# Moving one pair's tail terms, one addition and four operand splits in a 2x2-block seven-product kernel

## The chip, the cores and the metric

One Trainium2 chip, one core. The time is that of the device, in microseconds, for one execution of the whole program. Engines are named as the profile names them: PE is TensorE's matmul, DVE is VectorE, ACT is ScalarE, POOL is GpSimd, SP is SyncE, which here only issues DMAs. Each engine works through its own queue strictly in the program's order; semaphores tie the queues together.

## What is computed

All in float32, on x of 8 sequences, 256 tokens and width 1024. First a gated feed-forward block (width 2752) with a rank-16 adapter per sequence, added to x; then a projection with a mixture of eight rank-16 experts, added again.

```python
def lora_add(base, inp, A, B):
    Ab = A[layer_idx][lora_indices]
    Bb = B[layer_idx][lora_indices]
    t = jnp.einsum('bri,bni->bnr', Ab, inp)
    return base + jnp.einsum('bor,bnr->bno', Bb, t) * SCALE
gate = lora_add(jnp.einsum('bnh,fh->bnf', x, W_gate), x, A_gate, B_gate)
up = lora_add(jnp.einsum('bnh,fh->bnf', x, W_up), x, A_up, B_up)
act = jax.nn.silu(gate) * up
down = lora_add(jnp.einsum('bnf,hf->bnh', act, W_down), act, A_down, B_down)
...
x = x + down
...
gates = jnp.sum(jax.nn.one_hot(topi, E, dtype=weights.dtype) * weights[..., None], axis=-2)
h = jnp.einsum('btd,erd->bter', x, A)
lora_out = jnp.einsum('bter,bte,eor->bto', h, gates, B)
x = x + jnp.einsum('btd,od->bto', x, W) + 2.0 * lora_out
```

## The kernel before

**Tiling.** The tokens are worked in two halves of 1024. In each half three stages follow: GATE (gate and up, 22 pairs of weight tiles; pair 0 holds the 64 leftover rows of gate and of up, and the adapters' first factors), DOWN (12 pairs in three groups of four, whose depths are 4, 4 and 3) and OUT (5 pairs; pair 0 holds the experts' first factors and the router). Every pair is a 2x2 block product made with seven products in place of eight, numbered 1, 2, 5, 6, 7, 4, 3 in the usual order. A product (p, j) multiplies one 128x512 weight block by operand j, a block of the activations. Operands 5, 6, 7 and 4 are differences of input blocks, made once per stage; products 1, 6, 7 and 4 of a pair share one PSUM bank and build on each other, with the intermediate value copied out in between.

**Float32 by three passes.** Each float32 factor is split into a rounded part (ScalarE, `xv_hi`, `wv_hi`) and a rest (VectorE, line 1360, `xv_lo`, `wv_lo`). A product is hi x hi, hi x lo and lo x hi for four k blocks: 12 matmuls of 128x512 (9 where the depth is 3). Weights lie in a ring of four (`WRING`), so at step n each engine prepares the weights of step n + 4 (`ahead`).

**The order.** `schedule(stage)` lists the steps of GATE and OUT by hand, `down_schedule()` those of DOWN; TensorE, ScalarE and VectorE each walk the same list (`ORDER`) and put their own work at each entry. A ("P", p, j) is a product, ("L", p, 11) and the like an adapter term, ("TAIL", 2, 0) four matmuls (`tail_terms`, line 956) that make the adapter term of the leftover tile row.

**What a step waits for.** `bank_free` holds the conditions on banks: product 1 of pair p waits for `a_read` of pair p - 2 (VectorE's `act0`, line 1369, has read that bank); product 6 for ScalarE's copy of the bank after product 1; product 7 for `u2_read`, the copy (`keep`, ACT line 1024, `xb<-chain`) after product 6; product 4 for the copy after 7. `tail_terms` waits for `b_read` of pair 1 and for `lb_split` to have counted the first two splits of the adapter's B rows. The second of these is `split_lb(half, 1)`: VectorE does it at ("L", 1, 12), behind `take_c`, `take_b`, `act0` and `take_d` of pair 1. One buffer, `lbw`, holds these rows, so the third set (`round_lb(half, 2)`) is rounded at TAIL's entry, once the tail's matmuls are through; the SP queue fetches it after `split_lb(half, 1)`.

**Pair 0's addition.** `take_v(half, st, p)` adds bank b to the copy made after product 6 (`v_read`). It stands at entry (p, 6), ahead of that entry's weight split. At (0, 6) VectorE then makes operand 4 (`x_sums`), ScalarE rounds it at (1, 6), VectorE splits it at (1, 6). ScalarE's `keep` of (0, 7) stands behind that rounding.

**DOWN.** `V_STEPS` says, for each group and operand, at which steps of DOWN its pieces are rounded by ScalarE; VectorE splits each piece one step later (`split_v`), behind that step's `evict` (line 1363, adds a bank into `xr`) and weight split. `DOWN`'s first steps are (0,1), (0,2), (1,1), (1,2), (0,5), (1,5), (0,6), (1,6), (0,7), (1,7), (0,4), (1,4), (0,3), (1,3): step 6 is (0,6), step 12 is (0,3). In `down_bank_free` product 7 waits for the eviction of 6, 4 for that of 7. The first product of a group with a new operand waits for all pieces of that operand (`down_v_ready`).

Of the kernel before, what the change touches and what calls it, by code (L numbers as in the profile page):

```python
# [11 lines left out]
TAIL = F - FULL * P  # L12
# [29 lines left out]
GATE, DOWN, OUT = 0, 1, 2  # L42
# [7 lines left out]
def schedule(stage):  # L50


    def products(*of):
        return [("P", p, j) for p, j in of]

    def terms(p, *of):
        return [("L", p, which) for which in of]

    if stage == GATE:
        at = products((0, 1), (0, 2), (1, 1), (1, 2), (0, 5), (1, 5), (0, 6), (1, 6), (0, 7)) + terms(0, 11, 22)  # L60
        at += products((1, 7), (0, 4)) + terms(0, 21)
        at += products((1, 4), (0, 3)) + terms(0, 12) + products((2, 1), (1, 3), (2, 2), (2, 5))
        at += terms(1, 11, 22, 21, 12) + products((2, 6), (3, 1), (2, 7)) + [("TAIL", 2, 0)] + products((3, 2))
        at += terms(2, 11, 22) + products((2, 4)) + terms(2, 21) + products((2, 3)) + terms(2, 12)
    else:
        at = products((0, 1), (1, 1), (0, 5), (1, 5), (0, 2), (1, 2), (0, 6), (1, 6), (0, 7)) + terms(0, 11, 22)
        at += products((1, 7), (0, 4)) + terms(0, 21)
        at += terms(1, 11, 22) + products((1, 4)) + terms(1, 21) + products((0, 3)) + terms(0, 12)
        at += products((2, 1)) + [("LOGITS", 1, 0)]
        at += products((1, 3)) + terms(1, 12) + products((2, 2), (2, 5)) + [("GATES", 2, 0)]  # L70
        at += products((2, 6), (2, 3)) + [("EXPERT", 2, 0)] + products((2, 7)) + [("EXPERT", 2, 1)] + products((2, 4))
        at += products((3, 1)) + terms(2, 11, 22, 12, 21) + products((3, 2))
    last = PAIRS[stage] - 1
    for p in range(3, last - (stage == GATE)):
        at += products((p, 5), (p, 6), (p + 1, 1), (p, 7)) + terms(p, 11) + products((p + 1, 2)) + terms(p, 22)
        at += products((p, 4)) + terms(p, 21) + products((p, 3)) + terms(p, 12)
    if stage == GATE:
        p, q = last - 1, last
        at += products((p, 5), (q, 1), (p, 6), (q, 2), (q, 5), (p, 7)) + terms(p, 11, 22) + products((q, 6), (p, 4))
        at += terms(p, 21) + products((q, 7), (p, 3)) + terms(p, 12) + products((q, 4), (q, 3))  # L80
        return at + terms(q, 11, 22, 21, 12)
    at += products((last, 5), (last, 6), (last, 3), (last, 7)) + terms(last, 11, 22, 12)
    return at + products((last, 4)) + terms(last, 21)
# [107 lines left out]
def earlier(p, j):  # L191
# [2 lines left out]
    return max((m for to, m in PIECE.values() if to == of and m < n), default=None)  # L194


V_STEPS = ({1: (-8, -7), 2: (-6, -5), 5: (-4, -3), 6: (-1, 0), 7: (1, 2), 4: (4, 5), 3: (7, 8)},
           {1: (19, 20), 2: (22, 23), 5: (24, 25), 6: (27, 28), 7: (29, 30), 4: (32, 33), 3: (35, 36)},
           {1: (47,), 2: (49,), 5: (51,), 6: (53,), 3: (55,), 7: (57,), 4: (60,)})
V_AT = {BEFORE[DOWN] + n: (g, j, i) for g, of in enumerate(V_STEPS) for j, ns in of.items() for i, n in enumerate(ns)}  # L200
V_PIECE = {V_AT[n]: m for m, n in enumerate(sorted(V_AT))}
# [7 lines left out]
def v_no(half, g, j):  # L209

    return len(V_PIECE) * half + max(V_PIECE[g, j, i] for i in range(len(V_STEPS[g][j]))) + 1

# [57 lines left out]
def pair_no(half, stage, p):  # L270
    return CHAIN_PAIRS * half + (PAIRS[GATE] if stage == OUT else 0) + p
# [30 lines left out]
def cond_resid_kernel(nc, x_t, w_gu, w_down, a_gu, b_gu, a_down, b_down, w_out, a_exp, b_exp, w_route,  # L302
                      adapter_of, language_of, identity, seq_scale, expert_no, out):
    with ExitStack() as ctx:
# [28 lines left out]
        def buf(s, f, c):  # L333
            return xb[:, s, f, c * CH:(c + 1) * CH]
# [106 lines left out]
        def bank_b(p):  # L441
            return ex[:, 0, :] if p in (1, PAIRS[GATE] - 1) else bc[:, 0, :]
# [915 lines left out]
        def _(dve):  # L1358
# [3 lines left out]
            def add(dst, one, other):  # L1362
                return nc.vector.tensor_tensor(dst, one, other, ALU.add)  # L1363
# [45 lines left out]
            def ahead(half, n):  # L1409

                if n + WRING < STEPS:
                    st = WAY[n + WRING][0]
                    split_step(half, st, n + WRING - BEFORE[st])
                if n - 1 in V_AT:
                    split_v(half, *V_AT[n - 1])
# [12 lines left out]
            def split_xs(half, st, j):  # L1428
                for i in range(4 if j in (1, 2) else 2):
                    split_x(half, st, j, i)  # L1430
# [34 lines left out]
            def x_sums(half, st, j):  # L1465
                for i in range(2):
                    x_sum(half, st, j, i)

            def take_v(half, st, p):
                g = pair_no(half, st, p)  # L1470
                x01 = buf(p % 2, 0, 1)
                dve.wait_ge(u2_read, g + 1)
                add(x01, x01, bank_b(p)).then_inc(v_read, 1)
# [37 lines left out]
            def take_d(half, st, p, dst=None):  # L1511
                g = pair_no(half, st, p)
                x01 = buf(p % 2, 0, 1)
                output_complete(dve, half, st, p, 12)
                dve.wait_ge(v_read, g + 1)
                if p == 0:
                    dve.wait_ge(v_ready, v_before(half, st) + VS)
                add(x01 if dst is None else dst, x01, bank_d).then_inc(d_read, 1)
# [204 lines left out]
            for half in range(HALVES):  # L1723
                for kind, p, j in ORDER[GATE]:
                    if kind == "P":
                        if (p, j) == (1, 6):
                            split_xs(half, GATE, SPLIT_AT[GATE][(p, j)])
                        if j == 6:
                            take_v(half, GATE, p)
                            if 2 < p < PAIRS[GATE] - 1 and p % 2:  # L1730
                                make_t(half, (p - 3) // 2, 6)
                        if (p, j) == (0, 3):
                            take_d(half, GATE, p, xr[:, 6, CH:NT])
                        if half or (p, j) != first[0]:
                            ahead(half, STEP[GATE][(p, j)])
                        if j == 5 and 2 < p < PAIRS[GATE] - 1:
                            act1(half, p - 1)
                            make_t(half, (p - 2) // 2 if p % 2 == 0 else (p - 3) // 2, 7 if p % 2 else 5)
                        if j == 6 and 2 < p < PAIRS[GATE] - 1 and p % 2:
                            make_t(half, (p - 3) // 2, 4)  # L1740
                        if (p, j) in SUM_AT[GATE]:
                            x_sums(half, GATE, SUM_AT[GATE][(p, j)])
                        if (p, j) in SPLIT_AT[GATE] and (p, j) != (1, 6):
                            split_xs(half, GATE, SPLIT_AT[GATE][(p, j)])
                        if (p, j) == (0, 3):
                            split_ranks(half)
                        if (p, j) == (2, 1):
                            split_lb(half, 0)
                        elif (p, j) == (2, 6):
                            act1(half, 1)  # L1750
                            make_t(half, 0, 5)
                        elif (p, j) == (3, 7):
                            dve.wait_ge(tail_silu, CHUNKS * (half + 1))
                            nc.vector.memset(xr[TAIL:2 * TAIL, 6, :], 0.0)
                            tail_product(half)
                        elif j == 5 and 3 <= p < PAIRS[GATE] - 1:
                            split_lb(half, p)
                    elif kind == "TAIL":
                        split_lb(half, 2)
                        add_tail(half)  # L1760
                    elif j == 11:
                        take_c(half, GATE, p, xr[:, 6, 0:CH] if p == 0 else None)
                    elif j == 22:
                        take_b(half, GATE, p)
                    elif j == 21 and p:
                        act0(half, p)
                    elif j == 12 and p:
                        take_d(half, GATE, p)
                        if p == PAIRS[GATE] - 2:
                            split_lb(half, p + 1)  # L1770
                        if p == 1:
                            split_lb(half, 1)
                for kind, p, j in ORDER[DOWN]:
                    if kind == "P":
                        at = STEP[DOWN][(p, j)]
# [37 lines left out]
                for kind, p, j in ORDER[OUT]:  # L1813
                    if kind == "P":
                        if (p, j) == (2, 6):
                            split_h(half)
                        if (p, j) == (1, 6):
                            split_xs(half, OUT, SPLIT_AT[OUT][(p, j)])
                        if j == 6:
                            take_v(half, OUT, p)  # L1820
                        ahead(half, BEFORE[OUT] + STEP[OUT][(p, j)])
                        if (p, j) in ((0, 1), (1, 1)):
# [110 lines left out]
```

## Time and profile before

| | |
|---|---|
| median of 3 runs | 1601.69 us (1601.62 to 1601.97) |
| the profiled execution's own time | 1601.73 us |
| its span | 1600.1 us |
| PE busy | 1578.2 us, 99% |
| DVE busy | 1167.2 us, 73% |
| ACT busy | 667.6 us, 42% |
| granted TensorE clock, mean | 0.999 of 2.4 GHz |

Times in the trace count from the start of the span. A busy share says how long an engine had an instruction in work; matmuls are pipelined, so their modelled ends overlap the next start, and idle time is best read from the starts. The releaser named behind an idle time is the work that ended last before it.

### The profile page before, as it was taken

The page shows a single profiled execution, that of the slowest core. Times are in us where ns is not written, and L with a number is a line of the kernel's source. Part 1 is how long each engine was busy: PE and PEld are TensorE (multiplying, and loading weights), DVE is VectorE, ACT ScalarE, POOL GpSimd, SP SyncE. Part 2 cuts the span into 40 slices and gives each one's busy share as a digit, 9 for nine tenths or more (in the row PEclk, how much of TensorE's full clock was granted, in tenths as well). Part 3 has the DMA queues.
Part 4 walks back from the last instruction along what each step waited for, and adds up shares of the span by engine and source line. Part 5 has one row for each costly group of instructions (what it writes and reads, how often), then busy time and mean ns, then how long its engine had stood idle before and what let it go on. Part 6 is the DMA issues. An engine that isn't in the chain of part 4 may idle for free. (4 is left out here: it accounts for less than half of the span.)

```text
span 1600.1 us, 19938 instructions
## 1 busy us (share of the span) xinstructions
PE 1578.2 (99%) x6904; PEld 1293.6 (81%) x6904; DVE 1167.2 (73%) x1810; ACT 667.6 (42%) x1096; POOL 142.4 (9%) x234
## 2 busy tenths in 40 slices
PE   6999999999999999999999999999999999999999
PEld 5788888888888888887888888888888788887787
DVE  7876666666688869788597666666666979688974
ACT  5643333333362425344365433333334524253532
POOL 4001000000001000000200000000000010000010
PEclk9999999999999999999999999999999999999999
DMA  6335333333364625224742343333335565333253
GB/s 201 103 113 211 109 109 109 109 109 109 116 224 170 237 73 178 92 93 154 140 103 78 109 175 109 109 109 109 109 109 181 189 211 179 106 123 132 79 128 71
DMA packets 99927, 211.01 MB, mean 132 GB/s; under 512 B 9811, under 2 KB 42835, under 8 KB 99827
## 3 DMA queue, kind: packets, MB, share of 16 engines
q1 hardware_dynamic: 79248, 147.48, 27.5%
q0 software_dynamic: 20576, 62.25, 12.5%
q8 instruction: 56, 0.92, 0.2%
q14 instruction: 45, 0.36, 0.1%
q10 hardware_dynamic: 2, 0.00, 0.0%
HBM read 152.54 MB, written 60.03 MB: 133 GB/s over the span
## 5 line engine op out<-in xcount | busy, mean ns | idle before, releaser
L1360 DVE TENSOR_TENSOR wv_lo<-stage,wv_hi 128x512 fp32r<-128x512 f32 (+1 forms) x312 | 210.4, 676 | 206.3 <-ACT wv_hi L1024 205.8
L922 PE MATMUL chain<-xv_hi,wv_hi 128*128 128x512 f32 x864 | 339.6, 393 | 12.6 <-DVE xv_lo L1360 6.1
L922 PE MATMUL chain<-xv_lo,wv_hi 128*128 128x512 f32 x864 | 337.5, 391 | 0.0
L922 PE MATMUL chain<-xv_hi,wv_lo 128*128 128x512 f32 x864 | 337.2, 390 | 0.0
L1024 ACT ACTIVATE wv_hi<-stage 128x512 fp32r<-128x512 f32 (+1 forms) x312 | 192.7, 619 | 339.5 <-PE cd L922 103.6
L1360 DVE TENSOR_TENSOR wv_lo<-sums,wv_hi 128x512 fp32r<-128x512 f32 (+1 forms) x234 | 158.3, 677 | 127.8 <-ACT wv_hi L1024 127.7
L1024 ACT ACTIVATE wv_hi<-sums 128x512 fp32r<-128x512 f32 (+1 forms) x234 | 144.5, 618 | 219.3 <-PE chain L874 65.2
L922 PEld LDWEIGHTS chain<-xv_hi,wv_hi 128*128 128x128 f32 x864 | 162.6, 188 | 52.1 <-ACT xb L1024 7.8
L1024 ACT ACTIVATE xb<-chain 128x512 f32<-128x512 f32 x171 | 101.7, 595 | 220.5 <-PE chain L922 116.9
L922 PEld LDWEIGHTS chain<-xv_hi,wv_lo 128*128 128x128 f32 x864 | 162.7, 188 | 34.4
L922 PEld LDWEIGHTS chain<-xv_lo,wv_hi 128*128 128x128 f32 x864 | 163.0, 189 | 33.8
L874 PE MATMUL chain<-xv_hi,wv_hi 128*128 128x512 f32 x352 | 138.0, 392 | 2.5 <-DVE xr L1363 2.5
L874 PE MATMUL chain<-xv_lo,wv_hi 128*128 128x512 f32 x352 | 137.1, 390 | 0.0
L874 PE MATMUL chain<-xv_hi,wv_lo 128*128 128x512 f32 x352 | 137.1, 389 | 0.0
L922 PE MATMUL cd<-xv_hi,wv_hi 128*128 128x512 f32 x320 | 125.5, 392 | 0.7 <-DVE xb L1363 0.4
L922 PE MATMUL cd<-xv_lo,wv_hi 128*128 128x512 f32 x320 | 124.9, 390 | 0.0
L922 PE MATMUL cd<-xv_hi,wv_lo 128*128 128x512 f32 x320 | 124.7, 390 | 0.0
L922 PE MATMUL bc<-xv_hi,wv_hi 128*128 128x512 f32 x304 | 119.3, 392 | 2.8 <-DVE xv_lo L1360 2.8
L922 PE MATMUL bc<-xv_lo,wv_hi 128*128 128x512 f32 x304 | 119.0, 392 | 0.0
L922 PE MATMUL bc<-xv_hi,wv_lo 128*128 128x512 f32 x304 | 119.0, 391 | 0.0
L1360 DVE TENSOR_TENSOR xv_lo<-xv_lo,xv_hi 128x1024 fp32r<-128x1024 f32 (+1 forms) x70 | 92.8, 1325 | 0.0
L588 POOL DMA_DIRECT2D act_dram<-xb x62 | 33.8, 545 | 629.1 <-DVE xb L1369 603.2
(151 smaller groups left out, 2500.1 us busy)
## 6 DMA issues: line engine op xcount, KB each, us to landing
stage<-w_gu SPq DMA_DIRECT2D x85, 512.0 KB, 4.4
xv_lo<-act_dram SPq DMA_DIRECT2D x28, 1024.0 KB, 6.9
act_dram<-xr POOLq DMA_DIRECT2D x92, 256.0 KB, 3.2
stage<-w_down SPq DMA_DIRECT2D x16, 1024.0 KB, 6.8
act_dram<-xb POOLq DMA_DIRECT2D x62, 256.0 KB, 2.3
xv_lo<-act_dram SPq DMA_DIRECT2D x14, 768.0 KB, 4.8
xb<-lb_dram SPq DMA_DIRECT2D x132, 64.0 KB, 4.4
xr<-x_t SPq DMA_DIRECT2D x32, 256.0 KB, 5.7
```

What stands on the lines that cost most here:

```text
L588: pool.dma_start(act_dram[half, i, REGION[j]], variant(j, i)).then_inc(stored[j], 16)
L874: mm = nc.tensor.matmul(bank_of(DOWN, p, j), wv[w][:, n % WRING, k * P:(k + 1) * P], x_operand(j, a, k), start=opens and k == 0 and (w, a) ...
L922: mm = nc.tensor.matmul(out_bank, wv[w][:, n % WRING, k * P:(k + 1) * P], x_operand(j, a, k), start=opens and first, stop=last, skip_group ...
L1024: return nc.scalar.activation(dst, src, ACT.Copy, **kw)
L1360: return nc.vector.tensor_tensor(dst, whole, high.bitcast(F32), ALU.subtract)
```

## The change

Three edits, all of order; no instruction is added or dropped.

```diff
-        at += terms(1, 11, 22, 21, 12) + products((2, 6), (3, 1), (2, 7)) + [("TAIL", 2, 0)] + products((3, 2))
+        at += terms(1, 11, 22, 21, 12) + products((2, 6)) + [("TAIL", 2, 0)] + products((2, 7), (3, 1), (3, 2))
...
-V_STEPS = ({1: (-8, -7), 2: (-6, -5), 5: (-4, -3), 6: (-1, 0), 7: (1, 2), 4: (4, 5), 3: (7, 8)},
+V_STEPS = ({1: (-8, -7), 2: (-6, -5), 5: (-4, -3), 6: (-1, 0), 7: (1, 2), 4: (5, 6), 3: (8, 9)},
...
                         if (p, j) == (1, 6):
                             split_xs(half, GATE, SPLIT_AT[GATE][(p, j)])
-                        if j == 6:
+                            take_v(half, GATE, 0)
+                        if j == 6 and p:
                             take_v(half, GATE, p)
```

The last edit stands a second time in VectorE's walk through OUT, with OUT in place of GATE. In GATE the four tail matmuls and product (2,7) come ahead of (3,1). Pair 0's addition moves from entry (0,6) to entry (1,6), behind the splits of operand 4. In group 0 of DOWN the pieces of operands 4 and 3 are rounded and split one step later.

TensorE's queue in GATE, from the last matmul of product (2,6) to the first of (3,2). `a_read` belongs to (3,1), `u2_read` to (2,7). Before:

```order
L922 MATMUL chain<-xv_hi,wv_lo 128x512
L922 MATMUL chain<-xv_hi,wv_hi 128x512 [waits w_ready,a_read]
...
L922 MATMUL chain<-xv_hi,wv_hi 128x512 [waits w_ready,u2_read]
...
L956 MATMUL ex<-ranks,lbw 128x512 [waits b_read,lb_split]
L956 MATMUL ex<-ranks,lbw 128x512 x3
L922 MATMUL cd<-xv_hi,wv_hi 128x512 [waits w_ready,c_read]
```

And now:

```order
L922 MATMUL chain<-xv_hi,wv_lo 128x512
L956 MATMUL ex<-ranks,lbw 128x512 [waits b_read,lb_split]
L956 MATMUL ex<-ranks,lbw 128x512 x3
L922 MATMUL chain<-xv_hi,wv_hi 128x512 [waits w_ready,u2_read]
...
L922 MATMUL chain<-xv_hi,wv_hi 128x512 [waits w_ready,a_read]
...
L922 MATMUL cd<-xv_hi,wv_hi 128x512 [waits w_ready,c_read]
```

The tail's four matmuls moved ahead of two products of twelve matmuls each, and these two changed places.

VectorE's queue in DOWN, steps 5 to 7: the lines with `xr<-xr` are the evictions of products (1,5), (0,6) and (1,6), the lines with `xv_lo` the pieces of operand 4. Before:

```order
L1363 TENSOR_TENSOR xr<-xr,cd 128x512 [waits acc_in3,product_done]
L1360 TENSOR_TENSOR wv_lo<-stage,wv_hi 128x512 [waits w_hi]
L1360 TENSOR_TENSOR xv_lo<-xv_lo,xv_hi 128x1024 [waits down_v_hi]
L1363 TENSOR_TENSOR xr<-xr,chain 128x512 [waits acc_in0,product_done]
L1360 TENSOR_TENSOR wv_lo<-stage,wv_hi 128x512 [waits w_hi]
L1366 TENSOR_TENSOR sums<-stage,sums 128x512 [waits stage_in0]
L1360 TENSOR_TENSOR xv_lo<-xv_lo,xv_hi 128x1024 [waits down_v_hi]
L1363 TENSOR_TENSOR xr<-xr,chain 128x512 [waits acc_in2,product_done]
```

And now:

```order
L1363 TENSOR_TENSOR xr<-xr,cd 128x512 [waits acc_in3,product_done]
L1360 TENSOR_TENSOR wv_lo<-stage,wv_hi 128x512 [waits w_hi]
L1363 TENSOR_TENSOR xr<-xr,chain 128x512 [waits acc_in0,product_done]
L1360 TENSOR_TENSOR wv_lo<-stage,wv_hi 128x512 [waits w_hi]
L1366 TENSOR_TENSOR sums<-stage,sums 128x512 [waits stage_in0]
L1360 TENSOR_TENSOR xv_lo<-xv_lo,xv_hi 128x1024 [waits down_v_hi]
L1363 TENSOR_TENSOR xr<-xr,chain 128x512 [waits acc_in2,product_done]
```

The eviction of (0,6) stands one split earlier, and each split of operand 4 one step later.

The same queue at steps 9 to 11, from the weight split of step 9 on; here `xv_lo` is the second piece of operand 3. Before:

```order
L1360 TENSOR_TENSOR wv_lo<-sums,wv_hi 128x512 [waits w_hi]
L1360 TENSOR_TENSOR xv_lo<-xv_lo,xv_hi 128x1024 [waits down_v_hi]
L1787 MEMSET ranks 128x4x64
L1788 MEMSET ranks 128x4x128
L1789 MEMSET xb 128x512
L1363 TENSOR_TENSOR xr<-xr,chain 128x512 [waits acc_in1,product_done]
L1360 TENSOR_TENSOR wv_lo<-stage,wv_hi 128x512 [waits w_hi]
L1363 TENSOR_TENSOR xr<-xr,chain 128x512 [waits acc_in3,product_done]
```

And now, where the `xv_lo` ahead of the memsets is the first piece and the other the second:

```order
L1360 TENSOR_TENSOR wv_lo<-sums,wv_hi 128x512 [waits w_hi]
L1360 TENSOR_TENSOR xv_lo<-xv_lo,xv_hi 128x1024 [waits down_v_hi]
L1788 MEMSET ranks 128x4x64
L1789 MEMSET ranks 128x4x128
L1790 MEMSET xb 128x512
L1363 TENSOR_TENSOR xr<-xr,chain 128x512 [waits acc_in1,product_done]
L1360 TENSOR_TENSOR wv_lo<-stage,wv_hi 128x512 [waits w_hi]
L1360 TENSOR_TENSOR xv_lo<-xv_lo,xv_hi 128x1024 [waits down_v_hi]
L1363 TENSOR_TENSOR xr<-xr,chain 128x512 [waits acc_in3,product_done]
```

The second piece moved behind three memsets, an eviction and a weight split.

## Rows read from the trace of the kernel before

**Rows 1.** The page's first part: busy us, share of span, instructions

```profile
PE 1578.2 (99%) x6904; PEld 1293.6 (81%) x6904; DVE 1167.2 (73%) x1810; ACT 667.6 (42%) x1096; POOL 142.4 (9%) x234
```

**Rows 2.** Waits of TensorE: us in total, times, longest us

```profile
PE chain L922 <- ACT xb L1024: 4.2, 4, 1.8
...
PE chain L874 <- DVE xr L1363: 2.5, 6, 0.6
...
PE chain L922 <- DVE xb L1369: 1.0, 2, 0.5
```

**Rows 3.** The chain of waits, one product in DOWN: start us, us, what

```profile
1284.42 2.72 PE bc L874 x12
```

**Rows 4.** Timeline, all engines, GATE, first half: start us, us, instruction [idle before]

```profile
68.61 0.39 PE L922 MATMUL chain<-xv_hi,wv_lo 128*128 128x512 f32 x1
...
69.52 0.50 PE L922 MATMUL chain<-xv_hi,wv_hi 128*128 128x512 f32 x1 [0.52 <-DVE xb L1369]
...
70.10 0.68 DVE L1360 TENSOR_TENSOR lbw<-xb,lbw 32x512 fp32r<-32x512 f32 x1
...
70.64 0.58 ACT L1024 ACTIVATE xb<-chain 128x512 f32<-128x512 f32 x1
```

**Rows 5.** Timeline of TensorE, a little later

```profile
75.13 1.09 PE L956 MATMUL ex<-ranks,lbw 96*128 96x512 f32 x4
76.06 0.40 PE L922 MATMUL cd<-xv_hi,wv_hi 128*128 128x512 f32 x1
...
78.88 0.73 PE L936 MATMUL bc<-ranks,lbw 96*128 96x512 f32 x2
```

**Rows 6.** Timeline, all engines, the same place in the second half

```profile
858.94 0.68 DVE L1360 TENSOR_TENSOR lbw<-xb,lbw 32x512 fp32r<-32x512 f32 x1
...
864.89 0.40 PE L922 MATMUL cd<-xv_hi,wv_hi 128*128 128x512 f32 x1
```

**Rows 7.** Timeline, all engines, DOWN steps 5 to 8, first half

```profile
482.34 1.22 DVE L1360 TENSOR_TENSOR xv_lo<-xv_lo,xv_hi 128x1024 fp32r<-128x1024 f32 x1
...
483.47 0.68 DVE L1363 TENSOR_TENSOR xr<-xr,chain 128x512 f32<-128x512 f32 x1
...
484.21 0.50 PE L874 MATMUL chain<-xv_hi,wv_hi 128*128 128x512 f32 x1 [0.58 <-DVE xr L1363]
```

**Rows 8.** Timeline, all engines, DOWN steps 9 to 12, first half

```profile
492.95 1.22 DVE L1360 TENSOR_TENSOR xv_lo<-xv_lo,xv_hi 128x1024 fp32r<-128x1024 f32 x1
...
495.44 0.39 PE L874 MATMUL bc<-xv_hi,wv_hi 128*128 128x512 f32 x1
495.44 0.63 DVE L1363 TENSOR_TENSOR xr<-xr,chain 128x512 f32<-128x512 f32 x1
...
496.58 0.69 DVE L1363 TENSOR_TENSOR xr<-xr,chain 128x512 f32<-128x512 f32 x1
```

**Rows 9.** Windows of VectorE: window, us, busy (instructions), PEclk, DMA share, GB/s

```profile
57.66:68.60 10.94, 10.76 (x15) 1.00 0.08 19
711.80:738.70 26.90, 26.64 (x36) 1.00 0.30 94
1500.60:1527.50 26.90, 26.64 (x36) 1.00 0.25 98
```

**Rows 10.** Timeline of TensorE, first matmul of (0,4) in OUT, first half

```profile
726.69 0.50 PE L922 MATMUL chain<-xv_hi,wv_hi 128*128 128x512 f32 x1 [0.81 <-ACT xb L1024]
```

**Rows 11.** Timeline, all engines, OUT: pair 0's `take_d`, then product (1,3)

```profile
738.07 0.67 DVE L1363 TENSOR_TENSOR xr<-xb,cd 128x512 f32<-128x512 f32 x1
...
738.79 0.50 PE L922 MATMUL cd<-xv_hi,wv_hi 128*128 128x512 f32 x1
```

**Rows 12.** Windows of TensorE, early in GATE, first half

```profile
21.20:24.70 3.50, 1.73 (x8) 1.00 0.95 286
24.70:28.10 3.40, 3.40 (x10) 0.51 0.57 208
```

**Rows 13.** All DMAs of the adapter's B rows, from issue to landing

```profile
DMA to landing us min/median/max: 1.7/4.5/8.6
```

More of the change, by code:

```diff
@@ L1818, in _ @@
                             split_xs(half, OUT, SPLIT_AT[OUT][(p, j)])
-                        if j == 6:
+                            take_v(half, OUT, 0)
+                        if j == 6 and p:
                             take_v(half, OUT, p)
```

## The prediction

> **What bounds the kernel now.** The page's first part comes first: TensorE is busy 1578.2 of 1600.1 us [rows 1], so an edit of order alone can win only what it waits, some 22 us with the start. The waits of TensorE come second, since they name the places [rows 2]: four waits on ScalarE's copies of a bank, 4.2 us; six on VectorE's evictions in DOWN, 2.5 us; two on `act0`, 1.0 us. The edits aim at all three kinds. What is left to ask is what each engine's queue looks like behind these places. The timeline shows that, and the windows of VectorE show whether it idles: from 57.66 to 68.60 it is busy 10.76 of 10.94 us, from 711.80 to 738.70 it is busy 26.64 of 26.90, and the same in the second half [rows 9]. In such a stretch VectorE is the bound. An exchange inside its queue finishes one thing earlier and another later, and TensorE gains only if nothing that was exchanged back is on its path. I use 2.72 us for a product [rows 3], and 0.06 us from the end of a VectorE instruction to the matmul that it releases: the eviction at 483.47 ends at 484.15, the matmul starts at 484.21 [rows 7]. A first matmul after a wait is 0.50 us long where others are 0.39, so each wait costs 0.11 us on top [rows 4, 7].
>
> **The tail between (2,6) and (2,7).** Removed is the wait of (3,1) for `act0`: the last matmul of (2,6) starts at 68.61, (3,1) only at 69.52, idle 0.52 us [rows 4]. Now the tail is next, and it needs `split_lb(half, 1)`. That is the VectorE instruction at 70.10, two places behind `act0` in the queue; it ends at 70.78 [rows 4]. So the tail can't start before 70.84, where (3,1) started at 69.52. TensorE is in order, so (2,7), (3,1) and (3,2) are queued behind it, though (3,1) has all it needs. The tail's four matmuls take 0.93 us (75.13 to 76.06) [rows 5], and 0.11 for the start: (2,7) at 71.88. Its own condition, the copy at 70.64, is met by 71.22 [rows 4], so taking away (3,1) as its cover costs nothing here. Two products later, at 77.32, comes (3,2), which stood at 76.06 [rows 5]: 1.26 us later. One thing comes back. Behind (3,2), the adapter term started at 78.88 where a product of 2.72 from 76.06 ends at 78.78 [rows 5]; it waited 0.10 for the third set of B rows, plus 0.11 for the start. That set is now rounded earlier, so 0.2 is saved. Net +1.06 in the first half. In the second half the split is at 858.94 to 859.62 [rows 6]: tail at 859.68, (2,7) at 860.72, (3,2) at 866.16 where it was 864.89 [rows 6], and 0.2 back: +1.07. Together **+2.13 us**.
>
> Who else is behind the new waits? ScalarE now waits at TAIL's entry for the fetch of the third set, with the copy of product (2,7) and the next weights behind it. VectorE waits for ScalarE in turn, ahead of its next weight splits. The fetch can be issued only once `split_lb(half, 1)` is done (70.78). The landing has a median of 4.5 us [rows 13], which gives 75.3 and a split near 76.6, ahead of the 80.04 at which the adapter term is due. I take nothing for it; its far end is a rival below.
>
> **Pair 0's addition.** Without it ahead of them, operand 4's differences start one 512-wide VectorE instruction earlier, 0.60 us at the pitch of such instructions in a full queue (496.58 less 495.44 holds two, 1.14) [rows 8]. ScalarE rounds sooner, and its copy behind that comes sooner; product (0,4), which waited 0.81 us at 726.69 [rows 10], starts 0.6 earlier, as does its like in the opening, among the four of [rows 2]. In OUT the next VectorE result that TensorE needs is pair 0's `take_d` at 738.07, ended 738.74, and (1,3) follows at 738.79 [rows 11]. All of VectorE's work ahead of that is the same sum as before, without idle time [rows 9], so `take_d` doesn't move and the 0.6 is waited again at (1,3). The same holds in the second half [rows 9], and in the opening, where VectorE has no slack from 57.66 until the split at 70.10 [rows 9]. Bounds: 0 and 3 x 0.6 = 1.8 us gained. I take **0**, since both joins were already waits on VectorE. In the second half's GATE the place has no wait before, and the addition's readers come several steps later: 0.
>
> **The pieces of operands 4 and 3.** In DOWN, (0,7) starts at 484.21 after 0.58 us of idle, on the eviction of (0,6), which stands behind the split at 482.34 [rows 7]. With the split behind it the eviction starts at 482.34 and ends at 483.02, before the 483.6 at which TensorE wants it: this wait goes. But operand 3's second piece was split at 492.95, ahead of three memsets, the eviction at 495.44 and a weight split [rows 8]. Now it is behind them. The queue is full, so with one split of 1.13 (483.47 less 482.34) [rows 7] fewer ahead of it the eviction starts at 494.31, eviction and weight split take 1.14 [rows 8], and the piece is split from 495.45 to 496.67. Product (0,3) is the first to use operand 3 and waits for both pieces: it starts at 496.73, where it started at 495.44 without a wait [rows 8]. With 0.11 for the start that is +1.40; whatever was gained at (0,7) is used up in waiting for it. The evictions that follow run in VectorE's slack. Both halves: **+2.80 us**. Lower bound per half: if the second piece came in time, (0,4) would still be held by the eviction of (0,7), for which VectorE's earlier sum is unchanged; about 0.3 would be gained, not the whole 0.58 and its start. Operand 4's second piece has the weight split, a sum and an eviction of time left, and costs nothing.
>
> **Sum.** 2.13 + 0 + 2.80 = 4.93 us on the profiled execution (1601.73), which is 0.04 above the median of 1601.69. Forecast 1606.6 us. Later waits in DOWN and OUT are measured from TensorE's own products, so they move with it and don't absorb the loss.
>
> **Rivals.** *The clock.* The granted clock was 0.51 over 24.70 to 28.10; TensorE had been busy only 1.73 of the 3.50 us before, and what follows 3.4 us at 1.2 in place of 2.4 GHz loses 1.7 us of work [rows 12]. There VectorE was the bound and hid it. The new wait at the tail is 69.00 to 70.84, 1.8 us, and as (2,6) ends 0.6 sooner in the first half, 2.4 there; nothing behind it would hide the slower stretch. One fall gives 1608.3, two 1610.0. Against it: TensorE is fed without a break on both sides, unlike at 24 us. The Trainium skill, "TensorE: Matmul & The Clock Gate", Part 1, says that the throttled clock is the default state and that activity releases it; by that rule a long wait of TensorE may be paid twice, and row and rule agree in direction. I give one fall 0.20, two or more 0.10.
>
> *Everything removed is won.* If no condition took the place of the removed ones, both waits for `act0` would go (1.0 and two starts, 1.2), the four 0.1s behind (0.4), the two at (0,7) (1.2 and starts, 1.4), and 1.8 from the additions: 4.8 us, 1596.9, faster. It decides by one point in each place: `split_lb(half, 1)` done when (2,6) ends (it was 70.78 against 69.00), and piece two of operand 3 split by 495. 0.04.
>
> *Operand 3 comes in time.* If VectorE gets a step ahead in DOWN, only the tail remains: +2.13 less 0.6, 1603.2. Against it is the full queue. 0.07. The mirror case, the tail without its wait and DOWN as computed, is +2.80 less 1.6, 1602.9: 0.03.
>
> *The additions' gain stays*: 1.2 less, 1605.4: 0.05. *ScalarE held by the fetch*: with the longest landing, 8.6 us [rows 13], it lands at 79.4, rounding and split (0.58 and 0.68, [rows 4]) end at 80.7 for a term due at 80.04, so +0.7 in each half, 1608.0: 0.03.
>
> **How the numbers follow.** The forecast has 0.48. With the clock cases, the additions' case and ScalarE's, 0.86 lies between 1604.9 and 1610.3; that is the range. A measurement of this kernel can tell about 0.2%, 3.2 us, from no change, so unchanged is 1598.5 to 1604.9: operand 3 in time and its mirror, 0.10. Faster 0.04, slower 0.86.
>
> **What would show it.** In the profile after: a wait of PE L956 (`ex<-ranks,lbw`) on DVE `lbw` L1360 of about 1.8 us in each half, somewhat more in the first, and none on DVE L1369; a wait of PE `bc` L874 on DVE `xv_lo` L1360 of about 1.4 us in each half and fewer on L1363 at (0,7); in OUT smaller waits at (0,4) and about 0.6 us more at (1,3); VectorE's and ScalarE's busy sums unchanged; a granted clock of 1.00 around the tail. Wrong would be the tail starting within 0.3 us of (2,6)'s end, (0,3) without a wait, or a stretch at half clock there.

## The result and the profile after

| | before | after |
|---|---|---|
| median | 1601.91 us (6 runs) | 1606.88 us (6 runs, 1606.20 to 1608.65) |
| ratio after / before | | 1.0035, 95% interval 1.0025 to 1.0045 |
| profiled execution, its own time | 1601.73 us | 1606.70 us |
| its span | 1600.1 us | 1605.0 us |

The change makes the kernel 5.0 us slower, where 4.9 were forecast from the trace. The page's first part after: the work is the same to 0.1% on TensorE, and 0.2% on ScalarE [rows 1].

```profile
PE 1578.2 (98%) x6904; PEld 1293.9 (81%) x6904; DVE 1166.7 (73%) x1810; ACT 669.0 (42%) x1096; POOL 142.0 (9%) x234
```

So the 5 us are waits. TensorE's waits after (us in total, times, longest), to be held beside [rows 2]:

```profile
PE ex L956 <- DVE lbw L1360: 3.7, 2, 1.9
PE bc L874 <- DVE xv_lo L1360: 3.0, 2, 1.5
...
PE chain L922 <- ACT xb L1024: 2.5, 4, 1.9
PE chain L874 <- DVE xr L1363: 2.2, 6, 0.5
PE cd L922 <- DVE xr L1363: 1.5, 2, 0.8
```

The waits on `act0` (DVE L1369) are gone, those on ScalarE's copies fell from 4.2 to 2.5. In their place stand two rows that before had no counterpart: the tail's matmuls on the split of the B rows, and `bc` in DOWN on a piece of an operand. The last row is pair 0's `take_d` in OUT; it was 0.2 before.

**The tail.** Timelines, all engines, first and second half, for [rows 4, 6]:

```profile
70.15 0.68 DVE L1360 TENSOR_TENSOR lbw<-xb,lbw 32x512 fp32r<-32x512 f32 x1
...
70.69 0.58 ACT L1024 ACTIVATE xb<-chain 128x512 f32<-128x512 f32 x1
...
70.89 1.20 PE L956 MATMUL ex<-ranks,lbw 96*128 96x512 f32 x4 [1.93 <-DVE lbw L1360]
```

```profile
861.41 0.68 DVE L1360 TENSOR_TENSOR lbw<-xb,lbw 32x512 fp32r<-32x512 f32 x1
...
862.15 1.20 PE L956 MATMUL ex<-ranks,lbw 96*128 96x512 f32 x4 [1.75 <-DVE lbw L1360]
```

The split ends at 70.83 and the tail's first matmul starts at 70.89. ScalarE's copy, which (2,7) needs, ends at 71.27, 0.65 us before (2,7) starts. TensorE's timeline goes on, for [rows 5]:

```profile
71.92 0.40 PE L922 MATMUL chain<-xv_hi,wv_hi 128*128 128x512 f32 x1
...
77.38 0.39 PE L922 MATMUL cd<-xv_hi,wv_hi 128*128 128x512 f32 x1
```

**DOWN.** Timeline, all engines, steps 6 to 12 of the first half, for [rows 7, 8]; the evictions are `xr<-xr,chain`:

```profile
483.40 0.68 DVE L1363 TENSOR_TENSOR xr<-xr,chain 128x512 f32<-128x512 f32 x1
...
490.61 0.50 PE L874 MATMUL chain<-xv_hi,wv_hi 128*128 128x512 f32 x1 [0.45 <-DVE xr L1363]
...
495.37 0.62 DVE L1363 TENSOR_TENSOR xr<-xr,chain 128x512 f32<-128x512 f32 x1
496.51 1.22 DVE L1360 TENSOR_TENSOR xv_lo<-xv_lo,xv_hi 128x1024 fp32r<-128x1024 f32 x1
...
497.87 0.47 PE L874 MATMUL bc<-xv_hi,wv_hi 128*128 128x512 f32 x1 [1.53 <-DVE xv_lo L1360]
```

Operand 3's second piece is split between two evictions, until 497.73, and (0,3) waits 1.53 us for it. The six waits on evictions in the table of waits are six still, since (0,4) now waits 0.45 us where (0,7) waited 0.58.

That VectorE's queue is full in this stretch too, as the prediction takes it, is shown by its window in the trace of before (window, us, busy, PEclk, DMA share, GB/s):

```profile
466.80:497.80 31.00, 30.80 (x45) 1.00 0.41 141
```

**OUT.** Timeline, all engines, for [rows 10, 11]:

```profile
728.59 0.50 PE L922 MATMUL chain<-xv_hi,wv_hi 128*128 128x512 f32 x1 [0.20 <-ACT xb L1024]
...
740.57 0.67 DVE L1363 TENSOR_TENSOR xr<-xb,cd 128x512 f32<-128x512 f32 x1
...
741.30 0.50 PE L922 MATMUL cd<-xv_hi,wv_hi 128*128 128x512 f32 x1 [0.76 <-DVE xr L1363]
```

The wait at (0,4) fell by 0.6, that at (1,3) rose by about as much.

How far TensorE is behind the trace of before, at a few starts (each is a start after less the start before):

| place | before | after | behind |
|---|---|---|---|
| GATE (0,4), first half | 45.76 | 45.23 | -0.53 |
| GATE, last matmul of (2,6), first half | 68.61 | 68.58 | -0.03 |
| GATE (3,2), first half | 76.06 | 77.38 | 1.32 |
| DOWN (0,1), first half | 461.70 | 462.76 | 1.06 |
| DOWN (0,3), first half | 495.44 | 497.87 | 2.43 |
| OUT (0,4), first half | 726.69 | 728.59 | 1.90 |
| OUT (1,3), first half | 738.79 | 741.30 | 2.51 |
| GATE, last matmul of (2,6), second half | 857.54 | 860.01 | 2.47 |
| GATE (3,2), second half | 864.89 | 868.64 | 3.75 |
| DOWN (0,1), second half | 1250.51 | 1254.04 | 3.53 |
| DOWN (0,3), second half | 1284.26 | 1289.15 | 4.89 |
| OUT (1,3), second half | 1527.61 | 1532.57 | 4.96 |

The -0.53 isn't the edit's gain as it stands; the wait at (0,4) fell by 0.62. The opening differs from execution to execution: at the last matmul of (2,6) in the first half e10 is 0.67 us ahead of the trace of before and e1 0.73 behind, and neither has the moved addition.

### The profile page after: what moved, and what is told of

The parts are those of the page before. It is cut to its first block and busy times, and to the rows that moved or that the text cites. A ratio compares the mean times of both kernels' runs of the same rounds, so it can differ in the third digit from the quotient of the medians.

```text
span 1605.0 us, 19938 instructions
## 1 busy us (share of the span) xinstructions
PE 1578.2 (98%) x6904; PEld 1293.9 (81%) x6904; DVE 1166.7 (73%) x1810; ACT 669.0 (42%) x1096; POOL 142.0 (9%) x234
```

## The experiments

**e1: the tail alone.**

```diff
-... products((2, 6), (3, 1), (2, 7)) + [("TAIL", 2, 0)] + products((3, 2))
+... products((2, 6)) + [("TAIL", 2, 0)] + products((2, 7), (3, 1), (3, 2))
```

> Only the first edit: the tail's four matmuls and (2,7) ahead of (3,1). Theory 1 (queue positions): the tail waits for split_lb(half, 1) in both halves, about 1.8 us each, (3,2) comes 1.3 us later in each, 0.2 comes back behind it: +2.1 us against the kernel before, near 1604.0, and the rest of the change's 5.0 us lies in the pieces. Rival (the clock): the loss is mainly the granted TensorE clock falling after the tail's wait; then runs of this kernel spread by about 1.7 us, those with a lower mean clock being the longer ones, and the median is nearer +3.8. Rival (additive gain hidden): if the additions had won something in the whole change, this run alone and the pieces alone would sum to clearly more than 5.0 us.

Measured: 1605.54 us against 1601.68, ratio 1.0024 (1.0015 to 1.0033), 11 runs from 1603.40 to 1607.39. That is +3.9, not +2.1. The waits have their forecast size, but the windows of TensorE (window, us, busy, PEclk, DMA share, GB/s) show a stretch at half clock behind the first tail:

```profile
69.00:73.00 4.00, 2.13 (x10) 1.00 0.26 87
73.20:76.50 3.30, 3.30 (x10) 0.50 0.77 239
76.60:80.00 3.40, 3.40 (x17) 1.00 0.61 229
```

And the timeline of TensorE, from the tail over two products to (3,2), shows what it costs:

```profile
71.60 1.20 PE L956 MATMUL ex<-ranks,lbw 96*128 96x512 f32 x4 [1.87 <-DVE lbw L1360]
...
72.64 0.40 PE L922 MATMUL chain<-xv_hi,wv_hi 128*128 128x512 f32 x1
...
79.71 0.39 PE L922 MATMUL cd<-xv_hi,wv_hi 128*128 128x512 f32 x1
```

The two products take 7.07 us, where they took 5.46 in the trace of the changed kernel (71.92 to 77.38): 1.6 us lost. At the second tail, with a wait of 1.75, the clock stayed up:

```profile
863.00:867.00 4.00, 3.96 (x17) 1.00 0.60 180
```

Time and mean clock of each run together suggest how often it fell: three runs at 0.999 took 1603.4 to 1604.2 us, eight at 0.998 or 0.997 took 1605.2 to 1607.4. The mean alone does not tell it. The trace of before has one stretch at half clock in the opening [rows 12], that of e7 has none and that of e8 has two, the second at 0.52 over 39.00 to 42.50, with a mean of 0.998 and a time of 1599.62, slightly under e8's median. And two of e1's three runs at 0.997, with 1605.16 and 1605.31, are the shortest of its eight. The clock rival is real in this kernel. It adds to the tails' own loss, which in this trace is 2.0 us for both without the slow stretch; it isn't the whole.

**e2: the operand pieces alone.**

```diff
-V_STEPS = ({... 4: (4, 5), 3: (7, 8)},
+V_STEPS = ({... 4: (5, 6), 3: (8, 9)},
```

> Only the operand pieces of group 0 in DOWN moved one step. Theory 1: the wait at (0,7) goes, a wait of about 1.5 us at (0,3) on the second piece of operand 3 takes its place, +1.4 us in each half, +2.8 in all, near 1604.7. Rival (the clock): the wait at (0,3) is 1.5 us and would now and then set the clock back; then some runs are 1.7 us longer. Rival (no net cost): if VectorE were a step ahead in DOWN, the time is 0.6 us below that of the kernel before.

Measured: 1604.67, ratio 1.0019 (1.0009 to 1.0028); +3.0. In the trace each half loses 1.4 us from the start of DOWN to the start of (0,3), and 1.5 by the product behind it. No run had a mean clock under 0.999, and in the profile the granted clock is 1.00 behind both waits, so no slower stretch shows here. Timeline, all engines:

```profile
496.62 0.47 PE L874 MATMUL bc<-xv_hi,wv_hi 128*128 128x512 f32 x1 [1.53 <-DVE xv_lo L1360]
```

**e3: pair 0's addition alone.** Its diff is the third edit of the change.

> Only pair 0's addition behind the splits of operand 4, in GATE and OUT. Theory 1: the wait at (0,4) of OUT shrinks by 0.6 us and the wait at (1,3) grows by 0.6, as take_d of pair 0 doesn't move in VectorE's full queue; in the opening the 0.6 is waited again at (1,3) and at (3,1): no difference (within 0.2 us of 1601.9). Rival (the gain stays): 0.6 us won at each of three places, -1.8 us, near 1600.1.

Measured: 1601.95, ratio 0.9999 (0.9990 to 1.0008): no difference. In the trace (0,4) of OUT comes 0.60 us earlier in both halves, and (1,3) gives 0.65 and 0.61 back. TensorE's waits:

```profile
PE cd L922 <- DVE xr L1363: 1.5, 2, 0.8
```

**e4: operand 4's pieces alone.**

```diff
-V_STEPS = ({... 4: (4, 5), 3: (7, 8)},
+V_STEPS = ({... 4: (5, 6), 3: (7, 8)},
```

> Of the operand pieces only those of operand 4 move one step (5, 6), operand 3 stays at 7, 8. Theory 1: the loss of the pieces lies wholly in operand 3's second piece, so this run has no wait at (0,3); (0,7) starts without its wait, (0,4) waits about 0.65 us for the eviction of (0,7): 0.3 us won in each half, near 1601.3. Rival (operand 4 is at fault): a wait at (0,4) of over 1.2 us, and a time above that of the kernel before.

Measured: 1601.62, ratio 0.9999 (0.9990 to 1.0009), so -0.1 where -0.6 was expected. There is no wait at (0,3), which shows operand 3's pieces to be the whole loss of e2. But the timeline, all engines, shows that the evictions go on holding TensorE:

```profile
489.70 0.50 PE L874 MATMUL chain<-xv_hi,wv_hi 128*128 128x512 f32 x1 [0.43 <-DVE xr L1363]
```

```profile
491.90 0.68 DVE L1363 TENSOR_TENSOR xr<-xr,chain 128x512 f32<-128x512 f32 x1
492.64 0.19 PEld L874 LDWEIGHTS chain<-xv_hi,wv_hi 128*128 128x128 f32 x1 [0.35 <-DVE xr L1363]
492.64 0.50 PE L874 MATMUL chain<-xv_hi,wv_hi 128*128 128x512 f32 x1
```

(0,4) waits for the eviction of (0,7), and (1,4) for that of (1,7), which ends at 492.58. Both have a first matmul of 0.50. What was won at (0,7) is all but gone at (0,3): 0.04 us is left of it in the first half and 0.09 in the second.

**e5: the changed kernel, with the split earlier.** In VectorE's walk through GATE `act0` of pair 1 goes behind the split:

```diff
-                    elif j == 21 and p:
+                    elif j == 21 and p > 1:
                         act0(half, p)
...
                         if p == 1:
                             split_lb(half, 1)
+                            act0(half, 1)
```

> The changed kernel, with VectorE's act0 of pair 1 moved behind take_d and split_lb(half, 1): the split stands one instruction (0.6 to 0.7 us plus act0's wait of 0.17 for the SiLU) earlier, act0 later, which has two products of cover in this order. Theory 1 (the tail waits for the split's place in VectorE's queue): the tail starts about 0.8 us earlier in each half, -1.6 us against the changed kernel, near 1605.2. Rival (the tail waits for take_b or for the fetch of the B rows, not for the split's place): no difference from 1606.9.

Measured: 1605.21, which is 1.7 us under the changed kernel (3.5 over its own runs of before, where the changed kernel was 5.0 over). The tail's waits are halved, and all 11 runs have a mean clock of 0.999 or more (1604.5 to 1606.4):

```profile
PE ex L956 <- DVE lbw L1360: 1.8, 2, 0.9
```

**e6: the changed kernel, with the split later.** `split_lb(half, 1)` goes behind `take_v(half, GATE, 2)`.

> The changed kernel, with split_lb(half, 1) moved behind pair 2's take_v, so that the tail's wait is about doubled, to some 3.6 us in each half. Theory 1: +1.8 us in each half against the changed kernel by the wait alone, near 1610.5. The clock theory: a wait of this length is followed by a stretch at 1.2 GHz in nearly every run, 1.7 us more for each, so near 1613.9, and the profile shows a granted clock of 0.5 for some 3.4 us behind one or both tails. If the spread of the changed kernel's runs has nothing to do with the clock, this run shows no such stretch and the first figure.

Measured: 1614.57 (5 runs, 1612.6 to 1616.4), 7.7 us over the changed kernel: beyond the clock theory's 7.0, and far from the 3.6 of the waits alone. Waits, then windows of TensorE around the two tails:

```profile
PE ex L956 <- DVE lbw L1360: 7.2, 2, 3.6
```

```profile
67.50:70.90 3.40, 1.53 (x7) 1.00 0.00 0
71.00:77.80 6.80, 5.15 (x12) 0.50 0.44 117
...
866.00:869.60 3.60, 1.44 (x6) 1.00 0.26 91
869.80:873.10 3.30, 3.30 (x10) 0.50 0.86 261
```

Both tails run into half clock, and no run of this kernel has a mean clock above 0.997. At the first the stretch begins inside the wait and goes on to 77.80, with 5.15 us of TensorE's work in it, at the second it has 3.3. Half of each is lost, 2.6 and 1.6 us; with 3.5 us more of waits (7.2 less 3.7) that is 7.7, an estimate from these rows that meets the measured time. What the expectation had too small is the length of the first stretch.

**e9: the tail alone, with the split earlier** (e1 with e5's edit).

> The kernel before with the first edit alone (as e1), and with act0 of pair 1 behind split_lb(half, 1) (as e5), so that the tail waits about 0.95 us in place of 1.8. The kernel e1 was 3.9 us slower than before, of which its trace shows 2 to 2.3 us at the two tails without the clock, and 1.6 us in one stretch at 1.2 GHz behind the first tail. Theory (a wait of 1.8 us often lowers the clock, one of 0.95 us does not): two waits shorter by 0.85 us and no stretch at half clock behind a tail: +0.4 us against the kernel before, near 1602.1, and a spread like that of the kernel before (about 1.8 us). Rival (the shorter wait lowers the clock as often): 1.7 us less than e1, near 1603.8, and a mean clock of 0.998 in about as many runs.

Measured: 1602.17, ratio 1.0003 (0.9994 to 1.0012). Of e1's 3.9 us, 3.4 are gone, twice what the two shorter waits account for. Three of 11 runs had a mean clock under 0.999 (1602.5 to 1603.6), so a fall behind this tail isn't excluded, though the profiled run has none; the one at 0.997 took 1602.47, only 0.3 over the median.

**e10: tail and pieces without the addition.**

> The changed kernel without the third edit: tail and pieces, pair 0's addition where it was. If the parts add (e1 +3.9, e2 +3.0, e3 0.3): near 1608.6 if each part carries its own loss of clock, 1606.6 to 1608.6 by how many of the runs have a stretch at half clock behind a tail. Theory 1 without the clock would say 1606.6 and no spread beyond that of before. Rival (the additions help the whole change by their 0.6 us): this kernel 0.6 us or more above the changed kernel at equal mean clock.

Measured: 1606.71 (5 runs), the same as the changed kernel; four runs at 1606.1 to 1606.8 with a mean clock of 0.999, one at 1608.72 with 0.998. The addition does nothing in the whole change either.

**e7 and e8: what could be kept.** In OUT, e7 makes `take_d` of pair 0 ahead of (0,3)'s weight work, with the moved addition:

```diff
+                        if (p, j) == (0, 3):
+                            take_d(half, OUT, 0, h_exp[:, CH:NT])
                         ahead(half, BEFORE[OUT] + STEP[OUT][(p, j)])
...
-                    elif j == 12:
-                        take_d(half, OUT, p, h_exp[:, CH:NT] if p == 0 else None)
+                    elif j == 12 and p:
+                        take_d(half, OUT, p)
```

> The kernel before with pair 0's addition moved (as in e3), and in OUT pair 0's take_d moved ahead of entry (0,3)'s weight split and sum, 1.2 us earlier in VectorE's queue. Theory 1 (the 0.6 us won at (0,4) is lost again only because take_d of pair 0 doesn't move): now the wait at (1,3) goes too, -0.8 us in each half, near 1600.2. Rival (something else holds (1,3), or a later place takes the gain): no difference from e3.

Measured: 1601.20, ratio 0.9995 (0.9986 to 1.0005), so not told from no change; the trace explains why 1.6 us didn't come. By (1,3), TensorE is 0.74 us earlier in the first half, and 0.81 in the second. Then a wait stands where none was, of the gates' transposes for the end of the routing. It returns 0.41 and 0.46, and with the slower start 0.47 and 0.52 by the product behind. So 0.27 us is kept in each half. Timeline, all engines:

```profile
744.90 1.23 DVE L1683 TENSOR_TENSOR xr<-xr 128x1024 f32<-128x1024 f32 x1
...
746.18 1.09 PE L974 MATMUL ex<-ident,xr 128*128 128x128 f32 x8 [0.26 <-DVE xr L1683]
```

e8 adds e4's edit, and takes two differences of DOWN a step later:

```diff
-                        if at in (7, 8):
-                            make_t(half, FT // 2 - 2, 6 if at == 7 else 4)
+                        if at in (8, 9):
+                            make_t(half, FT // 2 - 2, 6 if at == 8 else 4)
```

> The kernel before with what theory 1 would keep: e7's two moves, operand 4's pieces one step later and operand 3's left where they are (e4), and the two differences made at steps 7 and 8 of DOWN moved to steps 8 and 9, so that the eviction of (0,7) comes 0.6 us earlier. Theory 1: no wait left at (0,7), at most 0.1 at (0,4), -1.0 us in each half of DOWN and -0.8 in each OUT, near 1598.3. Rival (each wait that is removed comes back at the next VectorE result): within 0.5 us of the kernel before.

Measured: 1599.68, ratio 0.9988 (0.9979 to 0.9997): 2.0 us under the kernel before, the best version here, though 1.4 over its forecast of 1598.3. Of the 3.6 us that went into that figure some 1.6 are missing. The return at the transposes is about 1.0 of it: each OUT gives 0.3 in place of 0.8. Each half of DOWN gives 0.7 in place of 1.0, since (0,4) and (1,4) still start with a first matmul of 0.50 (488.79 and 491.73). Its waits on evictions in DOWN:

```profile
PE chain L874 <- DVE xr L1363: 1.4, 4, 0.5
```

Four are left of six; those at (0,7) are gone, and with the differences later what is held at (0,4) and (1,4) is too short to be listed.

## Why the prediction held, and where it didn't

**The tail** was forecast at +1.26 us at (3,2) and 0.2 back: the trace has 1.32 and, by the start of DOWN, 0.26 back. From the last matmul of (2,6) to the start of DOWN the halves lose 1.09 and 1.06, forecast 1.06 and 1.07. The clock rival put the first wait at 2.4 us; it was 1.93, since most of what the moved addition had won was already given back. The reason held against its rivals in e5, e6 and e9: the tail's start follows the place of `split_lb(half, 1)` in VectorE's queue in both directions, and with it the time.

**Operands 4 and 3**: forecast +1.29 at the start of (0,3) in each half, measured 1.37 (1.06 to 2.43) and 1.36 (3.53 to 4.89). With the slower start of the first matmul the forecast was +1.40, and two matmuls on the trace has 1.47 and 1.45 (495.89 to 498.42, 1284.71 to 1289.69). The mechanism is shown by e2 with operand 3's pieces late and e4 with them in place. The bound beside it was mis-sized: "about 0.3 would be gained" per half if operand 3 came in time. e4 won 0.06 in all by its median, which its runs can't tell from nothing, and 0.04 and 0.09 by its trace. The step left out the next one in the chain, (1,4) on the eviction of (1,7). The rival "operand 3 comes in time" would so have been near 1603.8, not 1603.2; it is disproved for the change itself.

**The addition at 0** was right by mechanism: in OUT 0.6 won at (0,4), 0.64 and 0.59 lost again at (1,3), and e3 and e10 show no effect. In the opening the wait at (0,4) fell from 0.78 to 0.16; 0.36 of that was returned by the second matmul of (1,3), 0.13 at pair 1's adapter terms, the rest at the tail. One reading under this term is loose: the two instructions that take 1.14 give 0.57 each, and 0.60 is the pitch of such instructions elsewhere in the queue (483.40 and 484.00 in the trace after). The term of 0 doesn't hang on it.

**The clock** is where the chances were off in kind. One fall was given 0.20 and more 0.10, and the profile after has none (the granted clock is 1.00 from 70.90 to 74.30). But of its six runs the two longest, 1608.09 and 1608.65, are those with a mean clock of 0.998, 1.4 and 2.0 us above the median of the other four; a fall behind a tail would give that, as e1's trace shows it. For these two runs themselves that is inferred, since no profile of them exists. So the "one fall" case is, as it seems, not a rival to the forecast but a share of the runs of one and the same kernel, a third here and about eight of 11 in e1. That also would be why the parts don't add: e1 and e2 sum to 6.9 us, the whole is 5.0, and with e1 at a mean clock of 0.999 (2.3) the sum is 5.3. The traces add up: 2.0 for e1's two tails without the slow stretch, 3.0 for e2, and 5.0 for the whole. The Trainium skill says in "TensorE: Matmul & The Clock Gate", Part 1, that the throttled clock is the default, which activity releases. The granted clock of 0.50 behind the waits of 1.87 us in e1 and 3.62 in e6 agrees with it. Why e1 fell more often than the whole change, with waits of nearly the same length, stays open.

## What to carry to other kernels

Before something is moved ahead of a waiting step to fill its wait, look up what the newcomer itself waits for: here the tail needed a result that stood two places behind the one it overtook, and everything that was ready queued up behind it. In a queue without idle time an exchange pays only if the last result that another engine needs moves too, and then the next wait must be priced as well; one or two waits further on e4 lost nearly all of its gain, and e7 0.47 of 0.74 us. And a wait of TensorE near 2 us in an otherwise unbroken stream should be costed with a chance of its being nearly doubled, as e1's 1.87 us was by 1.6.

## What the runs showed that was not expected

Waits of 1.75 to 1.93 us at the tail were followed by half clock in some executions and not in others of the same kernel: e1's profile has it behind the first tail, and at the second, with nearly the same wait, the clock stayed at 1.00; the profile of the changed kernel has it behind neither. The fall in e1 lasted some 3.4 us and took 1.6 us of work. At 3.6 us of wait it came at both tails. Behind the waits of about 1.5 us in DOWN there was none in the profile of e2, and none of its 11 runs had a mean clock under 0.999. The stretches at half clock in the opening cost little or nothing, as far as e7's profile with none and e8's with two can tell; one behind a tail is paid in full.
